# A transformer layer on eight cores: inverse deviations for two tiles at once, the loads of Wv and Wo placed behind them, the last tile's y over another queue

### Which function is being tuned?

```python
x = x + attention(layernorm(x))        # x: 8 sequences of 2048 x 1024, float32
x = x + ffn(layernorm(x))

def layernorm(x):
    return (x - mean(x)) / sqrt(var(x) + 1e-5)

def attention(x):                       # Wq, Wk, Wv, Wo: 1024 x 1024
    scores = (x Wq^T + bq) (x Wk^T + bk)^T / 32
    keep the 32 largest scores of each row, softmax over them
    return (p v) Wo^T + bo

def ffn(x):                             # inner width 4096
    # act_quant: 8-bit rounding by each row's absolute maximum
    # weight_quant: each weight to -1, 0 or 1 times the mean of abs(w)
    gate = silu(act_quant(x) weight_quant(w_gate)^T)
    up = act_quant(x) weight_quant(w_up)^T
    return act_quant(gate * up) weight_quant(w_down)^T
```

### What was edited?

GpSimd takes the inverse deviations of layer norm 1 for two tiles with one addition and one power. Its loads of Wv and Wo, and the first three of the feed-forward weights, stand at other places among the deviations and the odd tiles; the normalization of tile 13 stands before the deviations of tiles 14 and 15. VectorE's statistics and even tiles are reordered to fit. The two halves of the last tile's y are stored by SyncE's queue instead of GpSimd's. Layer norm 2 of one more tile (N_LN2A from 5 to 6) comes into the attention stage, and there and at the start of the feed-forward stage the orders of all engines are written anew; a part is shown.

```diff
-N_LN2A = 5
+N_LN2A = 6
...
-    mhalf = sbuf(big, "mhalf", [128, 1], F32)
+    mhalf = sbuf(big, "mhalf", [128, 2], F32)
...
             def rstd1(t):
+                n = t // 2 + 1
                 e.wait_ge(v_bn, t + 1)
-                e.tensor_scalar(out=rstd[:, t:t + 1], in0=mv[:, t, 1:2], scalar1=EPS, scalar2=None,
-                                op0=ALU.add).then_inc(g_ve, 1)
-                e.wait_ge(g_ve, t + 1)
-                if t == 0:
+                e.tensor_scalar(out=rstd[:, t - 1:t + 1], in0=mv[:, t - 1:t + 1, 1], scalar1=EPS,
+                                scalar2=None, op0=ALU.add).then_inc(g_ve, 1)
+                e.wait_ge(g_ve, n)
+                if t == 1:
                     e.wait_ge(g_const, 2)
-                e.tensor_tensor(out=rstd[:, t:t + 1], in0=rstd[:, t:t + 1], in1=mhalf[:],
+                e.tensor_tensor(out=rstd[:, t - 1:t + 1], in0=rstd[:, t - 1:t + 1], in1=mhalf[:],
                                 op=ALU.pow).then_inc(g_rstd, 1)
-                if t % 2 == 1:
-                    e.wait_ge(g_rstd, t + 1)
-                    e.tensor_scalar(out=mv[:, t, 0:1], in0=mv[:, t, 0:1], scalar1=rstd[:, t:t + 1],
-                                    scalar2=-1.0, op0=ALU.mult, op1=ALU.mult).then_inc(g_nm, 1)
+                e.wait_ge(g_rstd, n)
+                e.tensor_scalar(out=mv[:, t, 0:1], in0=mv[:, t, 0:1], scalar1=rstd[:, t:t + 1],
+                                scalar2=-1.0, op0=ALU.mult, op1=ALU.mult).then_inc(g_nm, 1)
...
-            rstd1(0)
             rstd1(1)
+            rstd1(3)
             ln1_xn(1)
-            rstd1(2)
-            rstd1(3)
+            rstd1(5)
             ln1_xn(3)
-            for i in range(4, 10):
-                rstd1(i)
+            rstd1(7)
             ln1_xn(5)
+            rstd1(9)
             ln1_xn(7)
-            rstd1(10)
             wvo_load(0)
+            wvo_load(1)
             ln1_xn(9)
+            wvo_load(2)
             rstd1(11)
-            wvo_load(1)
-            rstd1(12)
-            wvo_load(2)
-            rstd1(13)
             wvo_load(3)
-            rstd1(14)
             wvo_load(4)
             ln1_xn(11)
+            for i in range(5, 8):
+                wvo_load(i)
+            rstd1(13)
+            stage_load(0)
+            stage_load(1)
+            ln1_xn(13)
+            stage_load(2)
             rstd1(15)
-            wvo_load(5)
-            ln1_xn(13)
-            wvo_load(6)
-            wvo_load(7)
             ln1_xn(15)
-            for i in range(35):
+            for i in range(3, 35):
                 stage_load(i)
...
+            for hf in range(2):
+                e.wait_ge(v_y, NT + hf)
+                e.dma_start(out=y_d[S - 128:S, 512 * hf:512 * hf + 512],
+                            in_=x2l[1][:, 512 * hf:512 * hf + 512]).then_inc(d_yl, 16)
+            e.wait_ge(d_yl, 16 * 2)
...
             attnv(8)
+            scores(12, 0)
             trans_xq(3)
-            qprime(3, 3)
-            trans_p(10)
-            for i in range(12, 15):
-                scores(i)
+            scores(12, 1)
+            scores(13)
+            trans_xq(4)
+            trans_p(10, 0)
             attnv(9)
-            trans_xq(4)
-            trans_xq(5)
+            scores(14)
+            trans_p(10, 1)
             trans_p(11)
...
-            ln1_stats(0)
-            ln1_stats(1)
+            for i in range(4):
+                ln1_stats(i)
             ln1_xn(0)
-            ln1_stats(2)
-            ln1_stats(3)
+            ln1_stats(4)
+            ln1_stats(5)
             ln1_xn(2)
-            for i in range(4, 10):
+            for i in range(6, 9):
                 ln1_stats(i)
             ln1_xn(4)
+            ln1_stats(9)
             ln1_xn(6)
...
             fold(13)
+            ln2_stats(6)
+            x2_sum(10)
             top8(13, 0)
-            x2_sum(10)
+            ln2_scale(6)
             top8(13, 1)
+            ln2_out(6)
             top8(13, 2)
```

More of the change, by code:

```diff
@@ L72, with kt_uses @@
 PT_AFTER = {6: 0, 7: 1, 8: 4, 9: 5, 12: 8, 13: 9, 14: 10, 15: 11}
-N_LN2A = 5
+N_LN2A = 6
+N_KPE = 4
+def kt_uses(hh):
+    return sum(1 for j in range(2 * N_KPE, hh + 1) if j % 3 == hh % 3)
 def p_slot(t):
@@ L416, in _ @@
             stage_load(45)
+            clip(11)
             rstd_2(2)
-            clip(11)
-            clip(12)
             ternary_store(11)
             stage_load(46)
+            clip(12)
             ternary_store(12)
@@ L424, in _ @@
             clip(13)
+            clip(14)
             ternary_store(13)
             stage_load(48)
-            rstd_2(3)
-            clip(14)
-            clip(15)
             ternary_store(14)
             stage_load(49)
+            rstd_2(3)
+            clip(15)
             ternary_store(15)
@@ L435, in _ @@
             ternary_store(16)
-            rstd_2(4)
             stage_load(51)
             clip(17)
-            clip(18)
             ternary_store(17)
             stage_load(52)
+            rstd_2(4)
+            clip(18)
             ternary_store(18)
@@ L446, in _ @@
             stage_load(54)
-            rstd_2(5)
             clip(20)
-            clip(21)
             ternary_store(20)
             stage_load(55)
+            rstd_2(5)
+            clip(21)
             ternary_store(21)
@@ L454, in _ @@
             clip(22)
-            clip(23)
             ternary_store(22)
             stage_load(57)
-            clip(24)
+            clip(23)
+            rstd_2(6)
             ternary_store(23)
             stage_load(58)
+            clip(24)
             ternary_store(24)
@@ L484, in _ @@
                 stage_load(i)
-            rstd_2(6)
-            stage_load(73)
-            stage_load(74)
             rstd_2(7)
+            for i in range(73, 76):
+                stage_load(i)
             rstd_2(8)
-            stage_load(75)
+            rstd_2(9)
             stage_load(76)
-            rstd_2(9)
+            rstd_2(10)
             stage_load(77)
-            rstd_2(10)
+            stage_load(78)
             rstd_2(11)
-            stage_load(78)
             rstd_2(12)
             stage_load(79)
+            rstd_2(13)
             stage_load(80)
-            rstd_2(13)
             stage_load(81)
             rstd_2(14)
+            rstd_2(15)
             stage_load(82)
-            rstd_2(15)
             clip(32)
@@ L509, in _ @@
             clip(34)
+            clip(35)
             ternary_store(33)
             stage_load(84)
-            clip(35)
-            clip(36)
             ternary_store(34)
             stage_load(85)
+            clip(36)
             ternary_store(35)
@@ L530, in _ @@
             clip(40)
+            clip(41)
             ternary_store(40)
             stage_load(91)
-            clip(41)
-            clip(42)
             ternary_store(41)
             stage_load(92)
+            clip(42)
             ternary_store(42)
@@ L564, in _ @@
             x2_load(1)
[L565 to L570, removed]
+            for c in range(NT - 1):
+                e.wait_ge(v_y, c + 1)
+                e.dma_start(out=y_d[c * 128:(c + 1) * 128, :], in_=x2l[c % 2][:]
+                            ).then_inc(d_y[c % 2], 16)
                 if c + 2 < NT:
@@ L573, in _ @@
             e.wait_ge(d_y[0], 16 * 8)
-            e.wait_ge(d_y[1], 16 * 9)
+            e.wait_ge(d_y[1], 16 * 7)
         @blk.sync
@@ L590, in x_load, with k_trans @@
                             ).then_inc(d_x[t % 6], 16)
[L592 to L595, removed]
+            def k_trans(g, cc, hf):
+                hh = 2 * (4 * g + cc) + hf
+                e.wait_ge(v_kq, hh + 1)
+                if g:
                     e.wait_ge(p_dn, 4 * (g - 1) + cc + 1)
-                    e.dma_start_transpose(out=k_fm[cc][:, 16 * hf:16 * hf + 16, :], in_=kq[hh % 3][:]
-                                          ).then_inc(d_kt[hh % 3], 16)
+                else:
+                    e.wait_ge(a_t, PST["r", 15, 0] + 1)
+                e.dma_start_transpose(out=k_fm[cc][:, 16 * hf:16 * hf + 16, :], in_=kq[hh % 3][:]
+                                      ).then_inc(d_kt[hh % 3], 16)
             def x2_store(t):
@@ L662, in _ @@
             xr_load(6)
+            x2_store(5)
             xd_load(3)
-            x2_store(5)
             x2_store(6)
@@ L669, in _ @@
             x2_store(7)
+            x2_store(8)
             xd_load(5)
-            x2_store(8)
             xr_load(9)
             xr_load(10)
+            xd_load(6)
             x2_store(9)
@@ L676, in _ @@
             x2_store(10)
+            xr_load(12)
             x2_store(11)
-            xr_load(12)
+            x2_store(12)
             xr_load(13)
-            x2_store(12)
             gu_load(0)
+            xr_load(14)
             x2_store(13)
-            xr_load(14)
             gu_load(1)
+            x2_store(14)
             xr_load(15)
-            x2_store(14)
             gu_load(2)
```

(310 more changed lines are left out.)

22 lines of the change are left out of this document (10 added, 12 removed).

### What did one profiled run look like?

One profiled execution on the slowest core, in us unless ns is written; L12 is line 12 of the kernel. 1 busy time (PEld: TensorE's weight loads), 2 busy tenths in 40 slices (PEclk: granted clock), 3 DMA queues, 4 the chain that ended last, 5 costly groups with the idle time before them and its releaser, 6 DMA issues.

```text
span 1198.6 us, 16823 instructions; the slowest of 8 cores (1189.9 to 1198.6 us)
## 1 busy us (share of the span) xinstructions
PE 1135.3 (95%) x5832; PEld 526.5 (44%) x5832; DVE 625.7 (52%) x906; ACT 569.9 (48%) x561; POOL 256.3 (21%) x344
## 2 busy tenths in 40 slices
PE   5889999999999986998999899999999999999996
PEld 2544443345444443444445344444444444444442
DVE  3727999411599999458884244323335233443200
ACT  1446897844677866557999442502215012215000
POOL 0650111140555554112242441000000000000000
PEclk9789999999999998999999899999999999999998
DMA  9798667752988688879855876474212762214730
GB/s 279 234 198 258 208 215 245 249 173 105 292 275 303 237 294 287 287 272 313 282 179 151 298 265 218 110 164 113 71 71 57 161 170 71 71 36 94 157 101 35
DMA packets 104066, 227.62 MB, mean 190 GB/s; under 512 B 55856, under 2 KB 55856, under 8 KB 91696
## 3 DMA queue, kind: packets, MB, share of 16 engines
q0 software_dynamic: 25136, 138.47, 36.0%
q1 hardware_dynamic: 70688, 72.36, 21.5%
q10 hardware_dynamic: 8160, 15.73, 4.0%
HBM read 188.83 MB, written 29.36 MB: 182 GB/s over the span
## 4 chain that ended last, share of the span: by engine, by line
PE 73%; DVE 10%; issue 8%; DMA 5%; SPq 1%; POOL 1%; ACT 1%; DVEq 0%; POOLq 0%; ACTq 0%
PE psA L920 17%; PE psA L932 17%; PE psA L961 9%; PE psC L961 9%; PE psA L825 5%; PE psA L862 5%; PE psC L898 4%; DMA xs<-x 3%; PE psA L798 3%; PE psA L836 2%; DMA ut<-scr_tu 2%; DVE fh L1751 1%; DVE qinvx L1802 1%; PE psA L865 1%; PE psT L779 1%
## 5 line engine op out<-in xcount | busy, mean ns | idle before, releaser
L920 PE MATMUL psA<-gt,qx 128*128 128x512 fp8e4 x1024 | 244.9, 382 | 5.7 <-DMA ut<-scr_tu 5.7
L932 PE MATMUL psA<-ut,qx 128*128 128x512 fp8e4 x1024 | 242.6, 380 | 0.5 <-DVE h L1868 0.5
L1324 ACT ACTIVATE sg<-psA,sclg 128x512 f32<-128x512 f32 x128 | 87.7, 685 | 309.5 <-PE psA L920 309.1
L1868 DVE SCALAR_TENSOR_TENSOR h<-psA,sclu,sg 128x512 f32<-128x512 f32 x128 | 95.8, 750 | 224.7 <-PE psA L932 199.5
L920 PEld LDWEIGHTS psA<-gt,qx 128*128 128x128 bf16 x1024 | 100.1, 98 | 126.0 <-issue 10.3
L932 PEld LDWEIGHTS psA<-ut,qx 128*128 128x128 bf16 x1024 | 100.1, 98 | 121.6 <-issue 3.0
L825 PE MATMUL psA<-xn_fm,qx 128*128 128x512 bf16 x512 | 113.0, 379 | 2.8 <-ACT qx L1212 1.7
L961 PE MATMUL psC<-dt,k_fm 128*128 128x512 fp8e4 x512 | 111.2, 379 | 0.0
L961 PE MATMUL psA<-dt,k_fm 128*128 128x512 fp8e4 x512 | 111.2, 379 | 0.0
L333 POOL TENSOR_SCALAR stg<-stg,wm,wnm 128x2048 f32<-128x2048 f32 x48 | 101.2, 2112 | 38.1 <-DMA stg<-wd_r 12.3
L1238 ACT ACTIVATE stg<-stg 128x2048 f32<-128x2048 f32 x48 | 91.4, 1905 | 0.9 <-DMA stg<-wu_r 0.9
(11 more groups left out here) (153 smaller groups left out, 1263.0 us busy)
## 6 DMA issues: line engine op xcount, KB each, us to landing
stg<-wg_r POOLq DMA_DIRECT2D x32, 1024.0 KB, 7.9
stg<-wu_r POOLq DMA_DIRECT2D x32, 1024.0 KB, 7.4
stg<-wd_r POOLq DMA_DIRECT2D x32, 1024.0 KB, 8.8
gt<-scr_tg SPq DMA_DIRECT2D x17, 512.0 KB, 6.0
ut<-scr_tu SPq DMA_DIRECT2D x17, 512.0 KB, 9.7
xs<-x SPq DMA_DIRECT2D x16, 512.0 KB, 7.0
x2r<-x SPq DMA_DIRECT2D x16, 512.0 KB, 6.5
scr_x<-x2r SPq DMA_DIRECT2D x16, 512.0 KB, 5.9
```

What stands on the lines that cost most here:

```text
L920: mm = e.matmul(psA[cc % 2][:, 0:512], qx[:, c, ic, :], gt[i][:, ic * 512:(ic + 1) * 512], start=(ic == 0), stop=(ic == NE - 1))
L932: mm = e.matmul(psA[cc % 2][:, 512:1024], qx[:, c, ic, :], ut[i][:, ic * 512:(ic + 1) * 512], start=(ic == 0), stop=(ic == NE - 1))
L1324: e.activation(out=sg[cc % 2][:], in_=psA[cc % 2][:, 0:512], func=AF.Silu, bias=0.0, scale=sclg[:, c:c + 1]).then_inc(a_sg, 1)
L1868: e.scalar_tensor_tensor(out=h[cc][:, oc * 512:(oc + 1) * 512], in0=psA[cc % 2][:, 512:1024], scalar=sclu[:, c:c + 1], in1=sg[cc % 2][:], ...
```

### What were the times without the change?

| what | value |
| --- | --- |
| time, median of 3 runs | 1201.33 us (1201.33 to 1205.89) |
| the profiled execution's own time | 1200.2 us |
| its span on the slowest core | 1198.6 us |
| spans of the eight cores | 1189.9 to 1198.6 us |
| TensorE busy | 1135.3 us (95%) |
| VectorE busy | 625.7 us (52%) |
| ScalarE busy | 569.9 us (48%) |
| GpSimd busy | 256.3 us (21%) |

### What happened to the run time?

Change in run time: -1.1%.

The changed kernel took 1189.27 us (median, 1188.39 to 1191.56) against 1201.33 us for the kernel before: a ratio of 0.9886, 95% interval 0.9868 to 0.9904. That is 1.1% faster: 12.1 us between the medians, 13.7 us by the ratio, where the prediction's sum was 6 us.

The account below looks back on a forecast made before the run. The prediction took TensorE's idle time to bound the opening's gain and VectorE to be as full as TensorE in attention. Opening, end and reordering: 1201.3 - 5 - 0.7 - 0.3 = 1195.3 us, range 1187 to 1203 us.

Parts of the forecast that it names:

- The end: End of the kernel: y's last half needs no 0.54 us from GpSimd; counted 0.5 to 1 us less, 0.7 in the sum.
- The opening: Start, before the scores: q' piece 3 runs before tile 15 is there, filling TensorE's idle time; about 5 us less.
- The part for the clock: Opening: up to 2.6 us less if q' piece 3 meets the high clock.
- The feared delay of x: Opening, rival: earlier weight loads on full DMA engines delay the last x tiles by 5 us; about 1205 us, slower: 0.08.
- the opening's gain is kept to the end: After the opening: TensorE is busy without a break for 200 us, so the shift of about 5 us is kept.
- The reordered middle: Attention stage: layer norm 2 of tile 6 moves in, earlier x2 sums offset some; counted 0 to 1 us less.
- a risk of 5 us more: Attention, rival: seven VectorE instructions, at most 5 us, lengthen it; with x tiles delayed about 1205 us, slower: 0.08.

### Why the direction was right and the size half of what came

The main cause of the gain (12.1 us between the medians, 13.7 us by the ratio) is the end of the program. The last store of y, moved from GpSimd's queue to SyncE's, lets GpSimd finish early. With that store moved alone the kernel took 1194.34 us against 1201.66 us (0.9925); with it put back alone into the changed kernel, 1197.20 us against 1202.05 us (0.9962, where the whole change gave 0.9886). The prediction had most of its 6 us from the opening and 0.7 us from the end. That the 1189.27 us still lie within its range of 1187 to 1203 us is owed to the width of the range, not to its sum: as to the size, that is luck.

- **The end was counted at 0.5 to 1 us; it is worth 7.5 to 8 us.** This is the step that failed. The prediction priced the store by GpSimd's 0.54 us of issuing, the last entry in the chain of work that ended last, and did not set that entry's end, 1189.2 us, beside the span's, 1198.6 us. The 9.4 us between them were in plain sight. Some 2 us of them are the store's landing. The rest is GpSimd's own: the DRAIN at the end of its stream took 7.34 us there, and the span ended 0.2 us after it. In the changed kernel, a late wait of GpSimd with no work behind it made the span go on 7.5 us after that wait was met, a late write of 0.10 us gave 7.6 us, and a late DMA of 32 KB that no one needed gave 9.5 us. With SyncE as the last to finish, the span ends 2.3 to 2.8 us after the last store's issue. In the changed kernel GpSimd's last store is issued at 1171.9 us, so its DRAIN, 1174.98 to 1182.15 us, lies under TensorE's last matmuls.
- The Trainium skill (DMA: Bandwidth & Descriptors, "Latency and other measured facts") gives about 1 us to the first byte for a DMA of GpSimd and about 600 ns for one of SyncE. By that page the other queue would be worth an estimated 0.4 us. The traces agree for the transfer (the halves landed 2.3 us after issue before, 2.0 us after, on the slowest cores) and show that the transfer isn't where the time was.
- **The opening was counted at about 5 us; it came to 3 to 4.5 us there, by the mechanism given.** GpSimd's order held q' piece 3, the last of the four pieces of q' before the scores: tile 13 was normalized only behind tile 15's deviation. Freed, that piece started on the slowest cores at 75.7 instead of 79.1 us, at the full clock (3.61 us instead of 6.21 us, granted clock 1.00 instead of 0.77 between 75 and 90 us). As a mean of the cores the scores began 4.5 us earlier than in the kernel before, and 2.9 us earlier than in the execution with the last store alone moved, whose opening is the old one. The part for the clock held on some cores only: on five of the eight that piece took 3.61 us before the change too. No run separates tile 13's earlier place from the deviations taken in pairs.
- **The feared delay of x happened too.** With the casting loads of Wv and Wo placed earlier, the statistics of the last tile of x started at 76.6 instead of 71.2 us on the slowest cores, 76.0 instead of 72.4 us as a mean of the eight; no run moves those loads alone. It cost less than feared: TensorE ran q' piece 3 meanwhile, and then waited 1.38 us for tile 14 and 0.45 us for tile 15 before the scores.
- **That the opening's gain is kept to the end holds in part; how much, these runs don't settle.** At V' 3.9 us of it were left, at tile 13's last rows of down 1.5 us. The change's opening alone took 1200.01 us against 1201.66 us (0.9976, interval 0.9956 to 0.9996), so some of it is kept, and those rows, too, came only 1.5 us earlier. But with the store put back into the changed kernel they came 4.0 us earlier (1151.95 instead of 1155.91 us). The prediction's reason, that TensorE is busy without a break for 200 us behind the opening, doesn't reach through attention, where TensorE is busy 82 to 86 of 100 us and VectorE 88.
- **The reordered middle was counted at 0 to 1 us less, with a risk of 5 us more (seven VectorE instructions of 0.76 us, which makes 5.3): it nets to nothing that these runs can see.** With one more tile of layer norm 2 in attention and the orders written anew, V' to gate took 303.0 us instead of 294.2 us, and the feed-forward stage gave it back (664.0 us instead of 670.4 us from gate to tile 13's last rows of down). From V' to those rows it is 967.0 us as a mean of the cores with the new order, and 967.1 us with the old order behind the same opening. Single profiled executions of either order spread over 964.6 to 967.1 us.

The parts account for the whole: the store alone and the opening alone multiply to 0.9925 x 0.9976 = 0.990, inside the measured 0.9868 to 0.9904. What GpSimd's DRAIN waits for stays open.

### What carries over to other kernels?

Compare the end of the last row in the trace with the end of the span before pricing a change at the end; a gap there is time like any other. Where GpSimd ends as slowly as here (7.5 us after its last wait, 9.9 us after its last store's issue), let its stream finish early: give the last waits and stores to an engine that ends quickly, as SyncE does here, and leave GpSimd nothing, not even a wait, in the last 10 us. Follow an earlier start of a long chain to the end of the kernel before counting it as gained, and over more than one execution: here what was left of it at the end scattered from 1.5 to 4.0 us.

### What did the runs show of the hardware?

The span went on 7.4 to 7.6 us after GpSimd's last wait was met, on every core, whether or not it had done any work after it; SyncE, which waited for its store to land (2.0 to 2.5 us), was through 2.3 to 2.8 us after the issue. The cost is the DRAIN that ends GpSimd's stream; SyncE's took 0.01 us in the kernels in which it stored the last halves of y. GpSimd's took 7.17 us in the four kernels in which it had issued 192 DMAs, whether the trace has 718 or 750 instructions of it, 7.25 us with 193 DMAs, and 7.33 to 7.34 us with 194; one at the start of the program, before any, took 0.17 to 0.18 us. So it needs no late DMA, but its length may depend on how many DMAs GpSimd issued before; no run has few of them.

And on the slowest core of the kernel before sixteen matmuls took 6.21 us at a granted clock of 0.57 (of its two levels, 1.2 and 2.4 GHz, mostly the lower), soon after a gap of 2.85 us in which TensorE waited for GpSimd. On the slowest core of the changed kernel as many of the same shape took 3.61 us, at 1.00, where the gap was 0.78 us. The gap alone does not decide it: on core 4 of the kernel before sixteen such matmuls took 3.62 us soon after one of 3.00 us.
